# A four-layer graph network: the second node pass in steps of 1024 nodes instead of 512

## What was changed

The pass goes over groups of 1024 nodes, in 98 groups and 13 further steps instead of 196 groups and 15. Its buffers are twice as wide, over nearly the whole arena of 79 units, and some rings have one buffer in place of two. Each step is made in two halves of 512: TensorE turns, multiplies and writes the same bank for both, and new semaphores tell it when ScalarE has read the first half. The prompt and delta products get a bank for each half. The statistics and norm scalars move from PSUM to SBUF and are made for 24 tiles at once (12 before). VectorE scales six of eight tiles with gamma, POOL two (two and two of four before). ScalarE takes the square root behind four of the eight x3 tiles (ahead of all four before) and ahead of the relu layers, and VectorE makes the Newton step's product before the statistics. POOL issues two gathers in a step, and adds beta in two halves around them. Several lags are shorter.

```diff
-new = Rings()
-read, x2, y2, x3, x3b, y4, y5, res = (new(4) for _ in range(8))
-readt, act1, x3t, h3 = (new(2) for _ in range(4))
-n4, scaled_n, dst_rows = (new(1)[0] for _ in range(3))
+W = 2 * K
+new = Rings(0, RING)
+read, x2, y2, x3, x3b, y4, y5, res = (new.wide(4) for _ in range(8))
+h3 = new.wide(2)
+readt, act1, x3t, scaled_n, at_dst = (new.wide(1)[0] for _ in range(5))
+dst_rows = [at_dst[:, i * 2 * P:(i + 1) * 2 * P] for i in range(4)]
+ON_POOL = 2
+ON_DVE = W - ON_POOL
+n4 = sb("nb_scaled_by_rstd", [P, ON_POOL * P])
 indexed = sem("nb_index_copied")
-gathered = Tally(pair("nb_gathered"), 1)
-b_readt, b_act1, b_prompt, b_small, b_x3t, b_u, b_delta = (
-    bank[0], bank[1], bank[2], bank[3], bank[4], bank[5], bank[6:8])
-C = 3 * K
-used = [0]
-def small(n):
-    used[0] += n
-    return b_small[:, used[0] - n:used[0]]
-stats_p = small(C * 6).rearrange("p (c s) -> p c s", s=6)
-gap_p, gap2_p, inverse_p = (small(C) for _ in range(3))
-mean2_p = [small(K) for _ in range(2)]
-gamma_p = small(P)
-HALF = K // 2
+gathered = Tally(pair("nb_gathered"), 2)
+b_readt, b_act1, b_x3t, b_u, b_prompt, b_delta = (bank[0], bank[1], bank[2], bank[3], bank[4:6], bank[6:8])
+C = 3 * W
...
-LAST = 15
-STEPS = NODE_GROUPS + LAST
-RANGE = full_range(NODE_GROUPS, LAST, 3)
+LAST = 13
+STEPS = WIDE_GROUPS + LAST
+RANGE = full_range(WIDE_GROUPS, LAST, 3)
...
+def raised(t, i):
+    return t + (FIRST_HALF, ALL)[i]
+PART = (FIRST_HALF, ALL - FIRST_HALF)
 with nc.Block() as block:
     @block.sync
     def _(sp):
-        sp_program(sp, step_done, "nb", NODE_GROUPS,
-                   [(0, read, load_rows(readout)), (3, x2, load_rows(tables[1]))],
-                   [(6, x3, load_rows(tables[2])), (15, res, load_rows(out)),
-                    (2, tiles(dst_rows), place_dst_rows)], STEPS, *RANGE)
+        sp_program(sp, step_done, "nb", WIDE_GROUPS,
+                   [(0, read, load_wide(readout)), (2, x2, load_wide(tables[1]))],
+                   [(5, x3, load_wide(tables[2])), (13, res, load_wide(out)),
+                    (2, dst_rows, place_dst_rows)], STEPS, *RANGE, stores_first=True)
...
-            if on(8):
-                pool.tensor_tensor(x3b[(u - 8) % 4], x3[(u - 8) % 4], wide["beta"][:], ALU.add)
-            if not isinstance(t, int) or t < NODE_GROUPS:
-                pool.tensor_copy(index_now[0][:, u:u + 1], dst_index[:, bass.ds(t, 1)]).then_inc(indexed, 1)
+            if on(7):
+                pool.tensor_tensor(half(x3b[(u - 7) % 4], 0), half(x3[(u - 7) % 4], 0), wide["beta"][:],
+                                   ALU.add)
+            live = not isinstance(t, int) or t < WIDE_GROUPS
+            if live:
+                pool.tensor_copy(index_now[u % 2][:, 0:2],
+                                 dst_index[:, bass.ds(t * 2, 2)]).then_inc(indexed, 1)
                 copies[0] += 1
-            if on(11):
-                for k in range(HALF, K):
-                    last = pool.tensor_scalar(tiles(n4)[k], tiles(y4[(u - 11) % 4])[k],
-                                              rstd[(u - 1) % 2][:, K + k:K + k + 1], zero_col[:], ALU.mult,
-                                              ALU.add)
+            if on(9):
+                for k in range(ON_DVE, W):
+                    last = pool.tensor_scalar(n4[:, (k - ON_DVE) * P:(k - ON_DVE + 1) * P],
+                                              tiles_of(y4[(u - 9) % 4])[k],
+                                              n_rstd[(u - 1) % 2][:, W + k:W + k + 1], zero_col[:],
+                                              ALU.mult, ALU.add)
                 last.then_inc(normed, ALL)
             else:
                 pool.sem_inc(normed, ALL)
-            if not isinstance(t, int) or t < NODE_GROUPS:
+            if live:
                 pool.wait_ge(indexed, copies[0] + copies[1])
                 pool.sem_inc(pool_checked, 1)
-                pool.indirect_dma_start(
-                    out=tiles(dst_rows)[u], out_offset=None, in_=readout,
-                    in_offset=bass.IndirectOffsetOnAxis(ap=index_now[0][:, u:u + 1],
-                                                        axis=0)).then_inc(gathered.add(u % 2), 16)
-            if on(11):
+                for k in range(2):
+                    pool.indirect_dma_start(
+                        out=dst_rows[u][:, k * P:(k + 1) * P], out_offset=None, in_=readout,
+                        in_offset=bass.IndirectOffsetOnAxis(ap=index_now[u % 2][:, k:k + 1],
+                                                            axis=0)).then_inc(gathered.add(u % 2), 16)
+            if on(7):
+                pool.tensor_tensor(half(x3b[(u - 7) % 4], 1), half(x3[(u - 7) % 4], 1), wide["beta"][:],
+                                   ALU.add)
+            if on(9):
                 pool.wait_ge(normed, due + ALL)
-                pool.tensor_tensor(scaled_n[:, HALF * P:], n4[:, HALF * P:], wide["gamma"][:, HALF * P:],
+                pool.tensor_tensor(scaled_n[:, ON_DVE * P:], n4[:], wide["gamma"][:, 0:ON_POOL * P],
                                    ALU.mult).then_inc(scaled, ALL)
             else:
                 pool.sem_inc(scaled, ALL)
             gathered.wait(pool, (u - 1) % 2)
             pool.sem_inc(pool_checked, 1)
-            if on(11):
+            if on(9):
                 pool.wait_ge(half_scaled, due + ALL)
                 pool.wait_ge(scaled, due + ALL)
-                pool.tensor_tensor(y5[(u - 11) % 4], scaled_n, x3b[(u - 11) % 4],
+                pool.tensor_tensor(y5[(u - 9) % 4], scaled_n, x3b[(u - 9) % 4],
                                    ALU.add).then_inc(step_done, 1)
...
-            if on(0):
-                act.wait_ge(readt_out, t + ALL)
-                act.activation(readt[u % 2], b_readt[:], ACT.Copy)
-            if on(6):
-                act.wait_ge(x3t_out, t + ALL)
-                act.activation(x3t[u % 2], b_x3t[:], ACT.Copy)
+            def x3_tiles(i):
+                if on(4):
+                    for k in range(i * K, i * K + K):
+                        act.activation(tiles_of(x3[(u - 4) % 4])[k], tiles_of(y2[(u - 4) % 4])[k], ACT.Copy,
+                                       scale=n_rstd[(u - 1) % 2][:, k:k + 1])
+            def result_tiles(first, end):
+                if on(12):
+                    for k in range(first, end):
+                        c = 2 * W + k
+                        act.activation(tiles_of(res[(u - 12) % 4])[k], tiles_of(y5[(u - 12) % 4])[k],
+                                       ACT.Identity, bias=n_shift[:, k:k + 1],
+                                       scale=n_rstd[(u - 1) % 2][:, c:c + 1])
+            def copy_turned(i):
+                if on(0):
+                    act.wait_ge(readt_out, raised(t, i))
+                    act.activation(half(readt, i), b_readt[:], ACT.Copy).then_inc(readt_copied, PART[i])
+                else:
+                    act.sem_inc(readt_copied, PART[i])
+                if on(5):
+                    act.wait_ge(x3t_out, raised(t, i))
+                    act.activation(half(x3t, i), b_x3t[:], ACT.Copy).then_inc(x3t_copied, PART[i])
+                else:
+                    act.sem_inc(x3t_copied, PART[i])
+            def prompt_hidden(i):
+                if on(0):
+                    act.wait_ge(act1_out, raised(t, i))
+                    act.activation(half(act1, i)[0:H, :], b_act1[0:H, :], ACT.Relu,
+                                   bias=col["b1"][:]).then_inc(act1_copied, PART[i])
+                else:
+                    act.sem_inc(act1_copied, PART[i])
+            def update_hidden(i):
+                if on(5):
+                    act.wait_ge(u_out, raised(t, i))
+                    act.activation(half(h3[u % 2], i), b_u[:], ACT.Relu,
+                                   bias=col["upd_c_node"][:]).then_inc(h3_copied, PART[i])
+                else:
+                    act.sem_inc(h3_copied, PART[i])
+            copy_turned(0)
+            x3_tiles(0)
             act.wait_ge(var_ready, t + ALL)
-            act.activation(root[:], var[0][:], ACT.Sqrt).then_inc(root_ready, ALL)
-            if on(5):
-                act.wait_ge(x3_read, t + ALL)
-                for k in range(K):
-                    act.activation(tiles(x3[(u - 5) % 4])[k], tiles(y2[(u - 5) % 4])[k], ACT.Copy,
-                                   scale=rstd[(u - 1) % 2][:, k:k + 1])
-            if on(1):
-                act.wait_ge(act1_out, t + ALL)
-                act.activation(act1[u % 2][0:H, :], b_act1[0:H, :], ACT.Relu, bias=col["b1"][:])
-            if on(7):
-                act.wait_ge(u_out, t + ALL)
-                act.activation(h3[u % 2], b_u[:], ACT.Relu, bias=col["upd_c_node"][:])
+            act.activation(n_root[:], n_var[:], ACT.Sqrt).then_inc(root_ready, ALL)
+            prompt_hidden(0)
+            update_hidden(0)
             act.wait_ge(shift_ready, t + ALL)
             act.sem_inc(act_waited, 1)
-            if on(14):
-                for k in range(K):
```

(245 more changed lines are left out.)

5 lines of the change are left out of this document (1 added, 4 removed).

## What the kernel has to compute

```python
def _layernorm(x): ...                     # over the 128 features, no scale or offset
x = _layernorm(x + L0(x))                  # computed for all nodes by the first node pass
x = _layernorm(x + L1(x))                  # x is "state 2" here
readout = segment_sum(x[col] * weights[col][:, None], row, N)
prompts = relu(readout @ W1 + b1) @ W2 + b2
x = _layernorm(x + (x + prompts))          # state 3
delta = relu(concat([x, aggregated, global]) @ upd_w1 + upd_b1) @ upd_w2 + upd_b2
y = x + delta
y = (y - mean(y)) * rsqrt(var(y) + 1e-5) * ln_gamma + ln_beta
x = _layernorm(x + y)                      # the output
```

## The kernel as it stood

| | |
|---|---|
| three runs | 4173.05, 4176.0, 4180.14 us |
| the profiled execution | 4162.9 us, its span 4161.1 us, mean granted TensorE clock 0.925 |
| busy over the whole span | TensorE 3099.7 us (74%), VectorE 3235.2 (78%), ScalarE 2688.3 (65%), POOL 2806.6 (67%) |
| second node pass, first and last small operation of its engines | 2329.89 to 3559.14 us |
| busy tenths of VectorE in 40 slices of 104 us | 6999999687444488756666499999989999598887 |

### Its profile

The page is one execution under the profiler, slowest core; times in us unless marked ns, Lnnn a source line. Parts: engine busy times, 40 slices in busy tenths (PEclk is TensorE's granted clock), DMA queues, the critical chain, the costliest instruction groups (busy, mean ns, idle before and its releaser), DMA issues. The chain is left out here.

```text
span 4161.1 us, 80143 instructions
## 1 busy us (share of the span) xinstructions
PE 3099.7 (74%) x17271; PEld 2140.3 (51%) x17271; DVE 3235.2 (78%) x13930; ACT 2688.3 (65%) x6780; POOL 2806.6 (67%) x3054
## 2 busy tenths in 40 slices
PE   3777777677488477757777588888888887698883
PEld 2777777444222144446666355555555555354442
DVE  6999999687444488756666499999989999598887
ACT  2999999766355344522222388888888887566664
POOL 3555555176777247746666488888888888567776
PEclk9999999898799789868888799999999999899997
DMA  4888888599688389745554455655555554555541
GB/s 143 293 292 294 291 294 292 203 316 310 202 291 274 116 283 297 252 112 102 109 102 77 110 189 196 200 194 198 199 192 194 198 199 149 163 160 148 151 143 43
DMA packets 577620, 829.26 MB, mean 199 GB/s; under 512 B 97371, under 2 KB 300425, under 8 KB 577494
## 3 DMA queue, kind: packets, MB, share of 16 engines
q1 hardware_dynamic: 499094, 716.87, 51.6%
q0 software_dynamic: 78400, 111.04, 11.0%
HBM read 445.33 MB, written 386.98 MB: 200 GB/s over the span
## 5 line engine op out<-in xcount | busy, mean ns | idle before, releaser
L580 PE MATMUL bank<-ident,arena 128*128 128x128 f32 (+1 forms) x4508 | 677.7, 294 | 735.5 <-POOLq L707 158.9
L580 PEld LDWEIGHTS bank<-ident,arena 128*128 128x128 f32 (+1 forms) x4508 | 517.0, 146 | 1014.2 <-issue 200.1
L687 POOL DMA_INDIRECT state<-arena,put_now x392 | 420.2, 1072 | 343.7 <-issue 118.5
L872 ACT ACTIVATE arena<-arena,na_shift,na_rstd 128x128 f32<-128x128 f32 x1274 | 510.1, 480 | 22.1 <-POOLq L850 11.6
L673 POOL DMA_INDIRECT arena<-state,index_now x392 | 415.5, 1060 | 152.8 <-issue 105.3
L1163 DVE BATCH_NORM_STATS2 bank<-arena 128x6 f32<-128x128 f32 x2352 | 502.1, 282 | 0.0
L845 POOL DMA_INDIRECT arena<-in_x_dram,index_now x392 | 372.2, 949 | 174.7 <-issue 95.1
L696 POOL DMA_INDIRECT readout<-arena,add_now x196 | 316.8, 1616 | 214.6 <-DMA readout<-arena,add_now 115.8
L1136 ACT ACTIVATE arena<-arena,shift,rstd 128x128 f32<-128x128 f32 x784 | 321.3, 485 | 0.0
L911 DVE BATCH_NORM_STATS2 na_stats<-arena 128x6 f32<-128x128 f32 x1568 | 320.7, 277 | 0.0
L1052 POOL TENSOR_TENSOR arena<-arena,n_beta 128x512 f32<-128x512 f32 x196 | 250.1, 1276 | 89.9 <-DVE rstd L1212 59.6
(11 more groups left out here) (326 smaller groups left out, 8215.3 us busy)
## 6 DMA issues: line engine op xcount, KB each, us to landing
state<-arena SPq DMA_DIRECT2D x196, 512.0 KB
readout<-zeros SPq DMA_DIRECT2D x198, 256.0 KB, 6.0
arena<-in_x_dram SPq DMA_DIRECT2D x98, 512.0 KB, 4.9
arena<-readout SPq DMA_DIRECT2D x196, 256.0 KB
arena<-state SPq DMA_DIRECT2D x196, 256.0 KB
state<-arena SPq DMA_DIRECT2D x196, 256.0 KB, 3.0
out_dram<-arena SPq DMA_DIRECT2D x196, 256.0 KB, 3.0
arena<-goes_on SPq DMA_DIRECT2D x147, 256.0 KB, 3.9
```

The source lines that it names most:

```text
L580: last = pe.transpose(to[0:width, k * P:(k + 1) * P], of[:, k * width:(k + 1) * width], ident[:])
L687: pool.indirect_dma_start(out=to_table, out_offset=bass.IndirectOffsetOnAxis(ap=put_now[u % 4][:, k:k + 1], axis=0), in_=from_ring[(u - at ...
L872: return act.activation(tiles_of(to)[k], tiles_of(of)[k], ACT.Identity, bias=shifts[(u - 1) % 2][:, c:c + 1], scale=n_rstd[(u - 1) % 2][:, ...
```

## Expected

The step, no single engine, was taken to bound the second node pass: 85 full steps x 11.5 us (978) plus 195 us of partial ones, about 1173 us against 1230, some 55 less; 4120 us predicted, range 4085 to 4163.

## On the chip

Change in run time: +4.1%.

The changed kernel takes 4351.09 us (median of four runs, 4341.54 to 4355.64), against 4176.31 us (4173.05 to 4180.14) before: a ratio of 1.0413, with a 95% interval of 1.04 to 1.0427. It is 175 us slower. The profiled execution has a span of 4347.6 us.

What follows compares the result with a forecast made beforehand.

Steps and rivals of the forecast that it cites:

- VectorE's work in a step: Wide step of the second node pass: two old steps less small operations plus two more scaled tiles, 11.2 us.
- about 1.3 us of small operations: VectorE in the wide step: small operations made once per 1024 nodes save about 1.3 us.
- ScalarE's sum: ScalarE in the wide step: 2 x 5.07 us of work plus one 0.76 us late start, 10.9 us.
- the handshakes of the two halves: Second half of a wide step: banks used twice add 0.4 to 0.6 us of waits between ScalarE and TensorE.
- The rival that the prediction named: Shared-bank handshakes serialise ScalarE and TensorE: 12.4 us a step, pass 1249 us, kernel about 4195; chance of slower 0.08.
- Fill and drain: Partial steps of the second node pass: 26 at about 7.5 us (195 us) instead of 30 at about 4.8 (145).

## Looking back

### Why the prediction was wrong

**The main cause.** The forecast was 4120 us, 56 us faster; the kernel took 4351.09 us, 175 us slower. The change moves the norm's small numbers from PSUM to SBUF, so VectorE's Newton product (128 x 24, a small part of the norm's reciprocal square root) now reads two tensors in SBUF, and POOL's elementwise instructions hold it off. It takes 2.03 us instead of 0.18 in 97 of its 111 executions. With one wait added, by which POOL lets the product go first, the whole change otherwise kept, the kernel took 4125.2 us, ratio 0.9889 (0.9872 to 0.9905); without that wait it takes 4351.09, ratio 1.0413. With the product left out it took 4148.34. So the change without this collision is a gain of about 1%, and the collision costs 203 to 226 us. In the profiles 191 us of that lie in the changed pass (1392 us against 1201).

**How 1.85 us a step became that much.** Undisturbed, a wide step takes 11.28 us and ScalarE ends it; VectorE is done at 10.54. The wait makes VectorE end it at 12.45 us: 1.17 us, about 99 us over the 85 full steps. Most of the rest comes with TensorE's clock. TensorE idles for 2.35 us ahead of the next step, the granted clock in that step is 0.76, and ScalarE waits for its products until 14.52 us; after 1.18 us of idle time the next step has 1.00. The mean full step of the changed kernel is (3625.98 - 2492.45) / 85 = 13.34 us (the starts of the first full step and of the one behind the last), which adds (13.34 - 12.45) x 85 = 76 us. The 15 us left over are in the partly filled steps. Where nine statistics took the place of the wait and VectorE was done at 12.28 us, the same pair of steps came back, 12.33 and 14.52 us, and 4316.93 us. Where TensorE got 1.0 us more work at the end of each step, 45 of the 49 full steps that followed about 1.5 us of idle time kept a clock of 0.95 or more, and all 16 that followed 3.8 to 4.0 us fell to 0.87 or less. The Trainium skill, page "TensorE: Matmul & The Clock Gate", section "HAM oscillation — how this bites in real kernels", describes a matmul kernel whose TensorE waits at every tile and starts each next tile at its lower clock. This trace has that picture at every second step only, 0.76 and 1.00 in turn: behind 2.35 us of idle time, and not behind 1.18.

**The step that failed.** The prediction summed VectorE's work in a step to 11.2 us from the old step's length and issue paces, with the small operations as savings ("about 1.3 us of small operations"), and let ScalarE end the step. Its terms, 2 x 5.9 - 1.3 + 0.6, add up to 11.1. It counted how many small operations there are and not where their operands lie or what POOL runs at that moment: it has no term for a wait of VectorE on POOL. Measured, VectorE was done at 12.39 us, of which 1.85 us are this wait, and it ended the step; without the wait it was done at 10.54, so its work was even overrated. The sum also has no term for what a late VectorE does to TensorE's clock in the next step (14.52 us instead of 12.45).

The kernel before shows what was lost. Its product reads one operand from a PSUM bank and runs beside POOL's elementwise instruction (2799.41 to 2800.15 us) in 0.17 us:

```profile
2799.41 0.74 POOL L1073 TENSOR_TENSOR arena<-arena,n_gamma 128x256 f32<-128x256 f32 x1
...
2799.93 0.17 DVE L1200 TENSOR_TENSOR product<-var,bank 128x12 f32<-128x12 f32 x1
```

In the changed kernel too, VectorE's large operations with one input in a bank and one in SBUF run beside POOL's first addition of beta and cost what they did (684 ns, 688 before). The first node pass keeps such small numbers in SBUF at no cost (0.17 to 0.18 us), but there POOL only issues gathers and copies their indices. That it is the place of the operands is read from these comparisons; no run puts one operand of the new product back into PSUM.

The Trainium skill, page "SBUF — State Buffer", section "SBUF: two separate sides", says that a VectorE operation with two SBUF inputs and a GpSimd operation that reads SBUF exclude each other, for the whole instruction of the one that starts first. The runs agree that it is held off: 0.18 us free, 2.03 us behind two POOL instructions, 4.19 us behind two longer ones. They differ in who wins and for how long: by the recorded starts the product came first, by 0.02 us in the changed kernel (2911.82 and 2911.84) and by 0.56 us where it waited 4.19, and still was held; and the hold lasted over two POOL instructions and not over one.

**The product among the gathers.** In the changed kernel the product misses POOL's gathers by a hair: it starts at 2911.82, and the second gather's issue ends at 2911.82. Half a gather earlier would not have been enough. With POOL's gathers later by one instruction the product started 0.41 us into the second one's issue and waited 4.19 us, 4497.38 us for the kernel.

**What held.** ScalarE's sum, 10.9 us, and half a microsecond for the handshakes of the two halves gave a step of 11.5 us; without the wait the trace has 11.28. The rival that the prediction named, halves that serialise on the shared banks, did not happen. Fill and drain were put too low: without the wait the pass took 2331.93 to 3533.4 us, 1201 us, against a forecast of 1173 and 1231 before. The 26 partly filled steps account for about 242 us of it (1201 - 85 x 11.28), 9.3 us each, where 7.5 was assumed. That the total of 4120 us lies close to the 4125.2 of the kernel without the wait is in part luck: the pass gained 30 us there and not 55, and the medians differ by 45.

**What stays open.** The changed kernel's profile has 25 us more ahead of the changed pass, in passes that the diff leaves alone; with POOL waiting for the product the pass started at 2331.93 us, as before. No run tells why. The share that goes with the clock (76 us) is worked out from the steps; filling TensorE by 1.0 us a step changed other starts as well (4321.48 us) and does not measure it. Why eight of the 43 steps behind 2.35 us of idle time lost less clock (0.87) is not known.

### What to carry to other kernels

For every small VectorE operation that a change moves to SBUF, ask whether it then reads two tensors there, and which POOL instruction runs or is queued at that moment; its price here was the rest of POOL's elementwise run (2.03 or 4.19 us) and not its own 0.18 us. Where POOL has time to spare, give VectorE the first turn with a semaphore and don't rely on timing: here a median of 0.26 us of POOL's idle time in a step bought about 220 us ((1.0413 - 0.9889) x 4170). When steps are joined by a common semaphore, look at how long TensorE idles at the end of one: a late engine is paid for twice if the clock falls in the next, as here (12.45 and then 14.52 us instead of 11.28 twice).

### What the runs showed of the hardware

- POOL's elementwise instruction holds off a two-tensor VectorE operation before its own start in the trace, when it is queued behind a gather with no wait between: held from 0.41 us into a gather's issue (0.56 us ahead of the next instruction's recorded start), not held at 0.10 us into one, nor at 1.00 us with POOL's next instruction behind a semaphore wait. That the queued instruction claims the access early is the reading of these three; the claim itself isn't seen.
- The hold lasts over elementwise instructions that follow one another: 4.19 us over two of them (1.28 and 2.34 us); it ended in the first gap of POOL.
- A gather's issue on POOL by itself held nothing: the product in the first node pass took 174 to 177 ns in all 106 of its steps, and one of them started 0.44 us into an issue.
- Alternating steps are a stable state: 12.45 and 14.52 us took turns over most of the pass, the granted clock at 1.00 and 0.76. In the 85 full steps 39 of 39 behind 1.18 us of idle TensorE time had 1.00, and 42 of 43 behind 2.35 us had 0.87 or less.
